# One pass per block for the high and low parts in the second stage of a two-layer adjacency kernel

### What is the reference?

```python
msg = x @ W + B
sens = exp(-(1.0 / adj - 1.0) ** 2 / (2 * 0.5 * 0.5))
x = layernorm(x + where(adj < 1.0, sens, 0.0) @ msg)          # layer 0
x_tangent = logmap0(proj(mobius_add(proj(mobius_matvec(weight, x)), hyp_bias)))
support_t = adj @ x_tangent                                   # layer 1
x = layernorm(x + proj(expmap0(relu(logmap0(proj(expmap0(support_t)))))))
```

### Which lines change?

Each of ScalarE and VectorE handles a split block with one instruction over 128 x 2048 elements, at the block's first slot, instead of two over 128 x 1024 at its two slots. The semaphore that told of TensorE's half-way point in a block is gone: a high-part buffer is reused once TensorE has finished the whole split block two before. TensorE waits once, for the whole low part.

```diff
-HALVES = (slice(0, T // 2), slice(T // 2, T))
...
-        def half_count(j, half):
-            return (half_done, j + 1) if half == 0 else late_count(SPLIT[j])
...
-            def split(m, u):
+            def split(m):
                 j = SPLIT.index(m)
                 act.wait_ge(adj_loaded[m % NL], late_loaded(m))
                 if j >= NS:
-                    act.wait_ge(*half_count(j - NS, u))
-                nc.scalar.activation(pair_hi[j % NS][:, HALVES[u], :], pair[m % NL][:, HALVES[u], :],
-                                     ACT.Copy).then_inc(hi_ready, 1)
+                    act.wait_ge(*late_count(SPLIT[j - NS]))
+                nc.scalar.activation(pair_hi[j % NS][:, :, :], pair[m % NL][:, :, :], ACT.Copy).then_inc(hi_ready, 1)
...
             for slot in range(SLOTS + 1):
-                if slot // 2 in SPLIT:
-                    split(slot // 2, slot % 2)
+                if slot % 2 == 0 and slot // 2 in SPLIT:
+                    split(slot // 2)
...
-            def split(m, u):
+            def split(m):
                 j = SPLIT.index(m)
-                dve.wait_ge(hi_ready, 2 * j + u + 1)
-                v.tensor_tensor(pair_lo[j % NS][:, HALVES[u], :], pair[m % NL][:, HALVES[u], :],
-                                pair_hi[j % NS][:, HALVES[u], :].bitcast(f32), ALU.subtract).then_inc(lo_ready, 1)
+                dve.wait_ge(hi_ready, j + 1)
+                v.tensor_tensor(pair_lo[j % NS][:, :, :], pair[m % NL][:, :, :],
+                                pair_hi[j % NS][:, :, :].bitcast(f32), ALU.subtract).then_inc(lo_ready, 1)
...
                     pe.wait_ge(tan_lo_ready, b + 1)
+                    pe.wait_ge(lo_ready, j + 1)
                     for t in range(T):
-                        if t % (T // 2) == 0:
-                            pe.wait_ge(lo_ready, 2 * j + t // (T // 2) + 1)
...
-                        if t == T // 2 - 1:
-                            last.then_inc(half_done, 1)
```

More of the change, by code:

```diff
@@ L227, in gnn_kernel @@
         lo_ready = sem("lo_ready")
-        half_done = sem("half_done")
         late_done = sem("late_done")
```

### Where does the old version spend its time?

How to read it: one execution, slowest core, us unless ns; L and a number is a source line. 1 busy time by engine, 2 the same in 40 slices (tenths; PEclk the granted TensorE clock), 3 DMA queues, 4 the chain that set the end, 5 groups by cost and what they waited for, 6 DMA issues and landing times.

```text
span 1950.2 us, 15165 instructions
## 1 busy us (share of the span) xinstructions
PE 1810.7 (93%) x4959; PEld 903.7 (46%) x4959; DVE 1692.3 (87%) x1903; ACT 1670.0 (86%) x1379; POOL 76.5 (4%) x126
## 2 busy tenths in 40 slices
PE   6877779798999898999999999999999999999995
PEld 3423324343444343444444444444444566666663
DVE  6998999999998999998989998999994687877787
ACT  8999999999999999999999999999992465555554
POOL 0000000000000000000000000000000000000001
PEclk9999989899999999999999999999999999999997
DMA  8555556676767666666666575666757999999993
GB/s 348 194 181 192 195 208 234 222 272 238 295 252 270 218 261 237 232 255 256 243 236 251 209 260 205 240 248 222 260 220 260 332 365 365 359 384 371 372 347 115
DMA packets 76063, 508.32 MB, mean 261 GB/s; under 512 B 9312, under 2 KB 10208, under 8 KB 18016
## 3 DMA queue, kind: packets, MB, share of 16 engines
q1 hardware_dynamic: 66240, 475.49, 65.4%
q0 software_dynamic: 9760, 31.99, 4.7%
HBM read 491.45 MB, written 15.99 MB: 260 GB/s over the span
## 4 chain that ended last, share of the span: by engine, by line
PE 43%; ACT 31%; DVE 13%; issue 12%; DMA 0%; SPq 0%; ACTq 0%; DVEq 0%; POOL 0%
PE acc L899 16%; ACT wt L418 10%; ACT wt L430 10%; ACT wt L424 8%; PE acc L993 7%; PE acc L928 7%; PE acc L940 3%; DVE wt L610 3%; PE acc L983 3%; DVE pair_lo L791 3%; PE acc L985 3%; PE acc L984 3%; DVE wt L604 2%; ACT pair_hi L494 1%; DMA pair<-in_adj 0%
## 5 line engine op out<-in xcount | busy, mean ns | idle before, releaser
L899 PE MATMUL acc<-wt,msg 128*128 128x512 f32 x2048 | 943.9, 609 | 97.3 <-DVE wt L610 97.3
L604 DVE SCALAR_TENSOR_TENSOR wt<-pair,wt 128x2048 f32<-128x2048 f32 x256 | 586.1, 2289 | 106.3 <-ACT wt L424 103.8
L899 PEld LDWEIGHTS acc<-wt,msg 128*128 128x128 f32 x2048 | 390.8, 195 | 602.4 <-issue 478.9
L610 DVE SCALAR_TENSOR_TENSOR wt<-pair,wt 128x2048 f32<-128x2048 f32 x256 | 584.7, 2284 | 0.0
L418 ACT ACTIVATE wt<-pair 128x2048 f32<-128x2048 f32 x256 | 485.3, 1896 | 9.3 <-PE acc L899 8.2
L424 ACT ACTIVATE wt<-wt 128x2048 f32<-128x2048 f32 x256 | 488.2, 1907 | 5.3
L430 ACT ACTIVATE wt<-wt 128x2048 f32<-128x2048 f32 x256 | 485.0, 1895 | 0.0
L791 DVE TENSOR_TENSOR pair_lo<-pair,pair_hi 128x1024 fp32r<-128x1024 f32 x174 | 210.1, 1219 | 76.7 <-ACT pair_hi L494 75.5
L928 PE MATMUL acc<-pair,tan 128*128 128x512 f32 x504 | 226.6, 592 | 0.0
L993 PE MATMUL acc<-pair,tan 128*128 128x512 f32 x440 | 196.2, 592 | 0.0
L494 ACT ACTIVATE pair_hi<-pair 128x1024 fp32r<-128x1024 f32 x174 | 174.8, 1048 | 16.3 <-PE acc L985 13.7
(11 more groups left out here) (156 smaller groups left out, 740.0 us busy)
## 6 DMA issues: line engine op xcount, KB each, us to landing
pair<-in_adj SPq DMA_DIRECT2D x398, 1024.0 KB, 5.6
other<-in_adj SPq DMA_DIRECT2D x51, 1024.0 KB, 6.9
early_sums<-part POOLq DMA_DIRECT2D x29, 256.0 KB, 5.5
part<-early_sums POOLq DMA_DIRECT2D x29, 256.0 KB, 6.7
x_in<-in_x_cols POOLq DMA_DIRECT2D x16, 256.0 KB, 5.8
tan<-in_x_cols SPq DMA_DIRECT2D x4, 1024.0 KB, 13.4
x_rows<-row POOLq DMA_DIRECT2D x16, 256.0 KB, 3.3
x_in<-x_rows POOLq DMA_DIRECT2D x16, 256.0 KB, 6.3
```

The lines of the kernel that those rows point to most:

```text
L604: v.scalar_tensor_tensor(buf, pair[b % NA][:, :, :], 0.5, buf, ALU.subtract, ALU.mult).then_inc(z_ready, 1)
L610: v.scalar_tensor_tensor(buf, pair[b % NA][:, :, :], 1.0, buf, ALU.is_lt, ALU.mult).then_inc(w_ready, 1)
L899: last = mm(acc0[odd][:, :], msg[:, b, t, :], wt[b % NX][:, t, :], start=(b == 0 and t == 0), stop=(b == NB - 1 and t == T - 1))
```

### What were the times without the change?

| what | before |
|---|---|
| median of 3 runs | 1952.87 us (1952.82 to 1952.93) |
| span of the profiled execution | 1950.2 us |
| PE busy | 1810.7 us (93%) |
| DVE busy | 1692.3 us (87%) |
| ACT busy | 1670.0 us (86%) |
| DMA | 508.32 MB, mean 261 GB/s |
| `pair_hi` copies (L494) | 174, 174.8 us |
| `pair_lo` subtractions (L791) | 174, 210.1 us |

### What was expected?

The prediction took TensorE to set the pace where the change acts. About 12 us of stands in unbroken runs plus about 4 us net around whole blocks gave +16 us, 1969 us, with 1957 to 1986 us for 8 times in 10.

### What happened to the run time?

Run time went up by 3.0%.

The changed kernel takes 2011.58 us (median of 4 runs, 2010.6 to 2013.19) against 1952.90 us for the kernel before: 58.7 us more, a ratio of 1.030 with a 95% interval of 1.0285 to 1.0314. The forecast was 1969 us, within 1957 to 1986 us.

The account below looks back on a forecast made before the run.

Parts of the forecast that it names:

- latency through two buffers: Split blocks: copy and subtraction start only when the block two before ends, taking 4.3 us against 2.8 us of TensorE work.
- That TensorE sets the pace: Where the change acts, TensorE's blocks make about 384 of some 396 us; savings fall nearly all on engines it doesn't await.
- 9.1 us of waits for the low part: TensorE's waits for the low part before the change, put at only 9.1 us in all.
- The passes at about 1.9 and 2.3 us: Per split block, ScalarE's copy goes from 2 x 1.05 to about 1.9 us, VectorE's subtraction from 2 x 1.22 to about 2.3.
- Unbroken runs of split blocks: In runs of 6, 5, 4, 3, 3 and 3 blocks, TensorE stands 1.5 us at 8 places, about 12 us.
- The row-finishing steps: Around whole blocks, these VectorE steps and longer ScalarE passes use up 1.9 us of slack in some rows: about +4 us net.
- The strongest way to the other side: Two buffers' run-ahead hides latency, shorter VectorE work removes most 9.1 us waits: about 1946 us; faster by over 0.2%, chance 0.08.

### Why the prediction missed the time

The direction was right; the size was not, 16 us forecast against 58.7 us measured. The step that failed is one term of the sum, the price of the short steps that finish a row. The mechanism that the forecast named first, latency through two buffers, is real but makes up only 15.6 us.

- That TensorE sets the pace, so that time saved on the other engines is worth nothing: right. The copies and subtractions became 9.7 and 11.0 us cheaper over the kernel, and the kernel became 58.7 us slower. The forecast's 9.1 us of waits for the low part were those of the weight loads alone; with the matmuls' own 2.9 us they were 12.0 us, which changes nothing here.
- The passes at about 1.9 and 2.3 us: right, 1.90 and 2.29 us.
- Unbroken runs of split blocks (blocks with no whole float32 block between them), where TensorE stands idle because a high-part buffer comes free too late, 12 us: right in place, too small by a quarter. With the row-finishing steps made independent on both engines, the kernel took 1940.31 us without the change and 1955.88 us with it: 15.6 us. The stands came in the six runs forecast. The first of each was 1.9 us instead of 1.5 us, since a copy began only 0.49 us after the start of the last matmul of the block that held its buffer, and the sum had 0.23 us for that matmul and about 0.1 us for all signals. Stands also came at every block of a run from the third on, most of them smaller than the first, and not at every second block.
- The row-finishing steps, "about 4 us net": this is the step that failed. It measured 43 us, the rest of the 58.7 us. The forecast gave each pair of blocks around a whole one 1.9 us of slack and took from it the busy time of the small steps. It did not follow the waits that the steps carry. ScalarE's 0.2 us step stands, in its program order, just ahead of the next block's copy and waits for a VectorE step; the change put that VectorE step behind a whole 2.29 us subtraction, which itself waits for ScalarE's copy. The two engines, which overlapped before, then work one after the other: at one such place a copy came 4.85 us after the last in place of 2.91 us, against 2.8 us of matmuls per split block. ScalarE's wait at this step grew from 12.1 to 38.1 us over the kernel, and two more of a row's five steps wait in the same way. Blocks multiplied whole, at 3.43 us each, make up for only part of it.
- The strongest way to the other side, that running ahead through two buffers would hide the latency: it did not. In this program order ScalarE cannot run ahead of a step that waits, and in the unbroken runs the buffers themselves hold it back.

The main cause, 43 of the 58.7 us, is that ScalarE and VectorE wait for each other in the row-finishing steps, with whole passes between them. It is shown by order alone: with ScalarE's row-finishing steps moved by half a block, so that four of a row's five stand behind a copy instead of ahead of it, and all work, waits and buffers kept, the changed kernel fell from 2011.58 to 1961.93 us, 49.7 us less. The same move took 10.9 us off the kernel before, so the change costs 20.0 us in that order. From the first split block to the last, the changed kernel took 450.8 us; it took 400.9 us with the moved steps and 400.9 us with the independent ones.

Parts of the change by themselves cost far less. The whole copy on ScalarE alone, with VectorE and TensorE in halves, took 1967.48 us (1.0064 of before). TensorE waiting once for the block, with half passes kept, took 1969.85 us (1.0092), but by stands that the changed kernel does not have. The changed kernel differs from the first of these only by VectorE's whole pass and TensorE's single wait, and takes 44.1 us more. So most of the loss needs VectorE's whole pass ahead of its steps too; that pass was not run by itself. A third buffer for the high and low parts, which bears on the 15.6 us of latency, was not tried either.

A small part of the 43 us is TensorE's clock. In the changed kernel 22 matmuls of the second stage, in three stretches, start every 0.43 us instead of every 0.23 us, which is 22 x 0.20 = 4.4 us. They went with the stands: where only about 16 us of stands were left, with independent steps or with the later slots, the granted clock was 1.00 in every window from 1560 to 1920 us.

### What carries over to other kernels?

When passes on two in-order engines are made longer, write down for each small step between them what it waits for and what stands behind it in its own queue: a wait ahead of the next long pass turns overlap into turns. Here it cost the length of the pass and not of the step: ScalarE waited 2.83 us for a step of 0.16 us that stood behind a pass of 2.29 us. Half passes are not only overhead; their seams are where the other engine's small results come out, and where a buffer comes free. If passes must be whole, issue the next long pass first and the waiting step behind it; here that one line of slots was worth 49.7 us with whole passes and 10.9 us with halves.

### What did the runs show of the hardware?

TensorE's clock fell after stands of about 2 us between bursts of work. The changed kernel's trace, TensorE's rows after a stand of 1.9 us ahead of one block and of 2.4 us ahead of the next:

```profile
1616.26 0.47 PE L975 MATMUL acc<-pair_hi,tan_hi 128*128 128x512 f32 x1 [2.23 <-DVE pair_lo L784]
1616.57 0.39 PE L976 MATMUL acc<-pair_lo,tan_hi 128*128 128x512 f32 x1
1616.80 0.40 PE L977 MATMUL acc<-pair_hi,tan_lo 128*128 128x512 f32 x1
...
1617.30 0.63 PE L976 MATMUL acc<-pair_lo,tan_hi 128*128 128x512 f32 x1
1617.73 0.63 PE L977 MATMUL acc<-pair_hi,tan_lo 128*128 128x512 f32 x1
```

The distance of starts goes from 0.23 us, the 2.4 GHz level, to 0.43 us, the 1.2 GHz level, in the middle of a block and one microsecond after work had begun again; by 1620.7 us it is back at 0.23 us. The granted clock of the window from 1560 to 1620 us is 0.98. The page TensorE: Matmul & The Clock Gate of the Trainium skill, section "What's actually happening", says that the array's clock is gated to one of two rates by how busy TensorE has been recently; the trace agrees, with these two levels and the fall behind two long stands. The same pair of stands near 1693 and 1698 us brought no fall: the window from 1680 to 1740 us has a granted clock of 1.00.
